# Head-pair stacks 2 to 7 of two self-attentions taken through a DRAM scratch, and a maxima split moved to GpSimd

### What does this kernel compute?

```python
x = LN(x + L0_attn(x))         # causal self-attention, 16 heads of 8, scores times rel_emb[clip(|i-j|,0,16)]
x = LN(x + L0_xattn(x, ctx))   # 16 query heads, one key/value head of 8
x = LN(x + L0_ffn(x))          # h = x + attention(LN(x)); h + moe(LN(h)): full self-attention, 16 heads of 8
x = LN(x + L1_attn(x)); x = LN(x + L1_xattn(x, ctx)); x = LN(x + L1_ffn(x))

scores = einsum('bhqd,bhkd->bhqk', q, k) / sqrt(8)   # both touched attentions
out = einsum('bhqk,bhkd->bhqd', softmax(scores), v)
```

### What was edited?

The stacks of pairs 0 and 1 are made as before. For pairs 2 to 7, SyncE stores rows of the parts to a DRAM scratch, in the order of the products, and loads them back into place in `QS` and `KS`, in two rounds (pairs 2 and 3, then 4 to 7). A round is 14 stores, a wait for all of them, and 4 loads for each pair (8, then 16). Four more transfers lay the last 8 rows of each half from constant tiles. In the full attention the eight small operations that split the maxima of a group go from VectorE to GpSimd.

```diff
+LATE_PAIRS = (range(2, 4), range(4, PAIRS))
+def keep_rows(sp, kept, w, part, products, pairs, src, stored):
+    rows = slice(pairs[0] * 2 * HD8, (pairs[-1] + 1) * 2 * HD8)
+    for product in range(PRODUCTS)[products[part]]:
+        sp.dma_start(kept[w, product, rows, :], src[rows, part, :]).then_inc(stored, 16)
+def lay_rows(sp, kept, w, dst, pairs, laid):
+    for u in pairs:
+        for head in range(2):
+            at = (2 * u + head) * HD8
+            sp.dma_start(dst[head * HROWS:head * HROWS + MAXROW, u, :], kept[w, :, at:at + HD8, :]).then_inc(laid, 16)
+def lay_last_rows(sp, dst, src, laid):
+    for head in range(2):
+        sp.dma_start(dst[head * HROWS + MAXROW:(head + 1) * HROWS, 2:, :], ...).then_inc(laid, 16)
+def lay_stacks(c, sp, kept, QS, KS, PARTS, KEY_TAIL, ready, stored, laid, tails):
+    lay_last_rows(sp, QS, c.NOUGHT, tails)
+    lay_last_rows(sp, KS, KEY_TAIL, tails)
+    for r, pairs in enumerate(LATE_PAIRS):
+        for part in range(NPART):
+            for w, products in enumerate((QUERY_PRODUCTS, KEY_PRODUCTS)):
+                if r == 0:
+                    ready(part, w)
+                keep_rows(sp, kept, w, part, products, pairs, PARTS[:, w], stored)
+        sp.wait_ge(stored, 16 * 2 * PRODUCTS * (r + 1))
+        for w, stack in enumerate((QS, KS)):
+            lay_rows(sp, kept, w, stack, pairs, laid[r])
 # narrow_causal_attention
+                lay_stacks(c, sp, kept, QS, KS, PARTS, c.NOUGHT, ready, s_stored, laid, s_tails)
                 early(sp)
 ...
-                    pe.wait_ge(s_qout, n // 2 + 1)
-                    pe.wait_ge(s_kout, n // 2 + 1)
+                    if n < 4:
+                        pe.wait_ge(s_qout, n // 2 + 1)
+                        pe.wait_ge(s_kout, n // 2 + 1)
+                    elif pair == 0 and n in (4, 8):
+                        wait_stacks(pe, laid, s_tails, n // 4 - 1)
 ...
-                        if pair and n + 2 < PAIRS:
-                            stack_keys(n + 2)
-                        if pair == 0 and n + 2 < PAIRS:
-                            queries(n + 2)
 ...
-                        if pair == 0 and n + 2 < PAIRS:
-                            queries_out(n + 2)
-                    if n + 2 < PAIRS:
-                        keys_out(n + 2)
 # narrow_full_attention
+                lay_stacks(c, sp, kept, QS, KS, PARTS, c.KEYTAIL, ready, s_stored, laid, s_tails)
                 operands.lay_parts(sp)
                 for t in range(GROUPS):
                     sp.wait_ge(s_nm, t + 1)
 ...
+                    elif u in (1, 2) and i == 0:
+                        wait_stacks(pe, laid, s_tails, u - 1)
 ...
-                    if i in (0, 3) and t + 2 < GROUPS:
-                        queries(2 * t + 4 + i // 3)
-                    if i in (2, 5) and t + 2 < GROUPS:
-                        keys(2 * t + 4 + i // 5)
 ...
-                def split_maxima(u):      # VectorE
 ...
+                msplit = Chain(s_msplit)  # the same eight operations on nc.gpsimd
+                for u in range(GROUPS):
+                    nm = NM[:, u % 2, :, :]
+                    pool.wait_ge(s_max, TILES * (u + 1))
 ...
```

More of the change, by code:

```diff
@@ L96, in __init__ @@
         self.NOUGHT = self.sb("NOUGHT", [P, S], BF16)
+        self.KEYTAIL = self.sb("KEYTAIL", [HROWS - MAXROW, S], BF16)
         self.ps_s = ctx.enter_context(nc.psum_tensor("ps_s", [P, 4, 512], F32))
@@ L164, in _ @@
                 nc.gpsimd.memset(c.NOUGHT[:, :], 0.0)
+                nc.gpsimd.memset(c.KEYTAIL[:, :], 0.0).then_inc(made, 1)
                 make_line(pool)
+                pool.wait_ge(made, 3)
+                nc.gpsimd.memset(c.KEYTAIL[0:NPART, :], 1.0)
             @block.tensor
@@ L309, in replicate, with wait_stacks @@
     return mm
+def keep_rows(sp, kept, w, part, products, pairs, src, stored):
[9 more added lines that the diff above has]
+    for head in range(2):
+        sp.dma_start(dst[head * HROWS + MAXROW:(head + 1) * HROWS, 2:, :],
+                     src[0:HROWS - MAXROW, :].rearrange("p (a s) -> p a s", a=1).broadcast_to(
+                         [HROWS - MAXROW, PAIRS - 2, S])).then_inc(laid, 16)
+def lay_stacks(c, sp, kept, QS, KS, PARTS, KEY_TAIL, ready, stored, laid, tails):
[10 more added lines that the diff above has]
+            lay_rows(sp, kept, w, stack, pairs, laid[r])
+def wait_stacks(engine, laid, tails, r):
+    engine.wait_ge(laid[r], 16 * 2 * 2 * len(LATE_PAIRS[r]))
+    engine.wait_ge(tails, 16 * 4)
 def keep_clock(c, bank, n):
@@ L395, in wait, with narrow_causal_attention @@
         engine.wait_ge(self.loaded, 16 * 3)
-def narrow_causal_attention(c, tag, weights, early):
+def narrow_causal_attention(c, tag, weights, early, kept):
     nc = c.nc
@@ L421, in narrow_causal_attention @@
         (s_mask, s_ones, s_tab, s_proj, s_part, s_less, s_v, s_vout, s_q, s_k, s_qout, s_kout,
-         scores, maxed, exped, turned, out_dve, out_act, products, s_ct, s_ftr, s_rden, s_ctx, s_rel) = (
+         scores, maxed, exped, turned, out_dve, out_act, products, s_ct, s_ftr, s_rden, s_ctx, s_rel,
+         s_stored, s_laid1, s_laid2, s_tails) = (
             c.sem(f"{tag}_{n}") for n in
             ("mask", "ones", "tab", "proj", "part", "less", "v", "vout", "q", "k", "qout", "kout",
-             "scores", "maxed", "exped", "turned", "out_dve", "out_act", "products", "ct", "ftr", "rden", "ctx", "rel"))
+             "scores", "maxed", "exped", "turned", "out_dve", "out_act", "products", "ct", "ftr", "rden", "ctx", "rel",
+             "stored", "laid1", "laid2", "tails"))
         full = [FULL[:, w, :] for w in range(2)]
@@ L428, in narrow_causal_attention @@
         keys = lambda qt: (qt + 1) * P
+        laid = (s_laid1, s_laid2)
         def stack_bank(first, u):
@@ L435, in _, with ready @@
             def _(sp):
+                def ready(part, w):
+                    if part < 2:
+                        sp.wait_ge(s_part, 2 * part + w + 1)
+                    else:
+                        sp.wait_ge(s_less, 2 + w + 1)
+                lay_stacks(c, sp, kept, QS, KS, PARTS, c.NOUGHT, ready, s_stored, laid, s_tails)
                 early(sp)
+                for r in range(2):
+                    wait_stacks(sp, laid, s_tails, r)
             @block.gpsimd
@@ L453, in queries @@
                 def queries(u):
-                    if u > 1:
-                        pe.wait_ge(s_qout, 2)
-                        pe.wait_ge(s_kout, u)
                     replicate(c, parts[0], c.SELQ, u, stack_bank(FIRST_Q, u)).then_inc(s_q, 1)
                 def stack_keys(u):
-                    if u >= 2:
-                        pe.wait_ge(s_qout, u + 1)
                     replicate(c, parts[1], c.SELK, u, stack_bank(FIRST_K, u)).then_inc(s_k, 1)
                 def score_pair(n, pair):
-                    pe.wait_ge(s_qout, n // 2 + 1)
-                    pe.wait_ge(s_kout, n // 2 + 1)
+                    if n < 4:
[3 more added lines that the diff above has]
+                        wait_stacks(pe, laid, s_tails, n // 4 - 1)
                     if n:
@@ L1067, in wait_parts, with narrow_full_attention @@
         sp.wait_ge(self.stored, 16 * NPART)
-def narrow_full_attention(c, tag, weights, operands):
+def narrow_full_attention(c, tag, weights, operands, kept):
     nc = c.nc
@@ L1111, in narrow_full_attention @@
          s_nt, s_nm, s_row, s_st, s_exp, s_pv, s_ct, s_ctt, s_rden, s_ctx, s_t1, s_c1, s_o, s_xb, s_fq, s_tile, s_inner, s_stat,
-         s_stats, s_rstd, s_n, s_t2) = (
+         s_stats, s_rstd, s_n, s_t2, s_stored, s_laid1, s_laid2, s_tails) = (
             c.sem(f"{tag}_{n}") for n in
@@ L1115, in narrow_full_attention @@
              "msplit", "nt", "nm", "row", "st", "exp", "pv", "ct", "ctt", "rden", "ctx", "t1", "c1", "o", "xb", "fq", "tile",
-             "inner", "stat", "stats", "rstd", "n", "t2"))
+             "inner", "stat", "stats", "rstd", "n", "t2", "stored", "laid1", "laid2", "tails"))
         w_all = 16 * NarrowWeights.LOADS
@@ L1123, in shared_uses @@
         def shared_uses():
-            order = [(w, u) for u in (2, 3) for w in "qk"] + [("n", 0)]
+            order = [("n", 0)]
             for t in range(GROUPS):
-                for u in (2 * t + 4, 2 * t + 5):
-                    if u < PAIRS:
-                        order += [("q", u), ("k", u)]
                 if t:
@@ L1142, in shared_bank_free @@
                 kind, n = user_before[use]
-                emptied = {"q": s_qout, "k": s_kout, "n": s_nm, "t": s_ctx}[kind]
+                emptied = {"n": s_nm, "t": s_ctx}[kind]
                 pe.wait_ge(emptied, n + 1)
@@ L1151, in _ @@
                     sp.wait_ge(s_nm, t + 1)
+                    if t == 1:
+                        sp.wait_ge(s_tails, 16 * 4)
                     for e in range(2):
@@ L1166, in _ @@
                     weights.BO[:, :].rearrange("p (a d) -> p a d", a=1).broadcast_to([P, QT, P]), ALU.add).then_inc(s_xb, 1)
```

(53 more changed lines are left out.)

### Where does the old version spend its time?

How to read it: one execution, slowest core, us unless ns; L and a number is a source line. 1 busy time by engine, 2 the same in 40 slices (tenths; PEclk the granted TensorE clock), 3 DMA queues, 4 the chain that set the end, 5 groups by cost and what they waited for, 6 DMA issues and landing times. The chain is left out here.

```text
span 435.1 us, 6669 instructions; the slowest of 8 cores (433.9 to 435.1 us)
## 1 busy us (share of the span) xinstructions
PE 375.6 (86%) x2312; PEld 215.6 (50%) x2312; DVE 255.6 (59%) x780; ACT 225.9 (52%) x472; POOL 71.7 (16%) x85
## 2 busy tenths in 40 slices
PE   4899999789987879877759999964999999887994
PEld 2354555434563441122134767662456556536794
DVE  5886785336855688895044242436676766255554
ACT  2587889148845335668725433401675766013521
POOL 7000000250033000000028980005000000023001
PEclk9999999899989997999996999995999999999999
DMA  3430000067800000000006000001810000000000
GB/s 60 92 28 1 2 2 2 0 176 154 253 3 1 0 3 1 3 3 3 0 0 194 0 2 0 2 0 41 241 46 1 2 2 0 2 0 2 0 2 12
DMA packets 26267, 14.48 MB, mean 33 GB/s; under 512 B 10925, under 2 KB 24314, under 8 KB 26234
## 3 DMA queue, kind: packets, MB, share of 16 engines
q1 hardware_dynamic: 25802, 13.86, 13.0%
q10 hardware_dynamic: 432, 0.20, 0.2%
HBM read 13.79 MB, written 0.13 MB: 32 GB/s over the span
## 5 line engine op out<-in xcount | busy, mean ns | idle before, releaser
L1374 DVE TENSOR_REDUCE c_NM<-ps_s 128x1 f32<-128x512 f32 x64 | 40.7, 683 | 6.2 <-PE ps_s L1192 6.1
L618 DVE CUSTOM_DVE_ANT_0 a_PR<-ps_s,a_TAB 128x128 f32<-128x128 f32 (+1 forms) x64 | 28.8, 487 | 11.6 <-PE ps_s L476 11.1
L555 ACT ACTIVATE a_PR<-a_PR,a_NM 128x128 f32<-128x128 f32 (+1 forms) x64 | 31.6, 555 | 2.2 <-DVE a_NM L624 2.2
L2287 PEld LDWEIGHTS ps_t<-expert_weights,f_HT 128*128 128x128 f32 x256 | 29.7, 192 | 3.3 <-issue 3.3
L2346 DVE SCALAR_TENSOR_TENSOR X<-ps_t,GATE,X 128x128 f32<-128x128 f32 x32 | 9.0, 344 | 37.0 <-PE ps_t L2287 37.0
L2322 ACT ACTIVATE f_HT<-ps_s,small_L_ffn_b 128x512 f32<-128x512 f32 x26 | 18.0, 691 | 23.5 <-PE ps_s L2261 23.5
L2287 PE MATMUL ps_t<-expert_weights,f_HT 128*128 128x128 f32 x256 | 29.7, 275 | 0.0
L2399 POOL TENSOR_SCALAR BH<-DIST 128x640 f32<-128x640 f32 x16 | 29.2, 1837 | 0.7
L1313 ACT ACTIVATE c_PT<-ps_t 128x512 f32<-128x512 f32 x42 | 23.9, 602 | 7.4 <-PE ps_t L1210 5.5
L2261 PE MATMUL ps_s<-XT,expert_weights 128*128 128x512 f32 x52 | 26.9, 652 | 0.0
L491 PE MATMUL ps_t<-ident,a_PR 128*128 128x128 f32 x160 | 25.4, 282 | 1.3 <-DVE a_PT L609 0.4
(11 more groups left out here) (418 smaller groups left out, 762.5 us busy)
## 6 DMA issues: line engine op xcount, KB each, us to landing
expert_weights<-in_L_ffn_w SPq DMA_DIRECT2D x16, 256.0 KB, 6.7
expert_weights<-in_L_ffn_w SPq DMA_DIRECT2D x24, 128.0 KB, 3.3
small_L_ffn_b<-in_L_ffn_b SPq DMA_DIRECT2D x1, 512.0 KB, 5.7
e_Wk<-in_L_xattn_Wk SPq DMA_DIRECT2D x1, 512.0 KB, 4.5
e_Wv<-in_L_xattn_Wv SPq DMA_DIRECT2D x1, 512.0 KB, 5.8
e_Wq<-in_L_xattn_Wq SPq DMA_DIRECT2D x1, 512.0 KB, 7.3
e_Wo<-in_L_xattn_Wo SPq DMA_DIRECT2D x1, 512.0 KB, 8.0
d_Wq<-in_L_attn_Wq SPq DMA_DIRECT2D x1, 512.0 KB, 5.5
```

The costliest lines, as they stand in the source:

```text
L555: nc.scalar.activation(PR[:, n % (LEAD + 1), qt, 0:k], PR[:, n % (LEAD + 1), qt, 0:k], ACT.Exp, bias=NM[:, n % (LEAD + 1), qt:qt + 1]).the ...
L618: rel.inc(nc.vector.tensor_tensor_reduce(out=PR[:, n % (LEAD + 1), qt, 0:k], in0=c.ps_s[:, qt, 0:k], in1=TAB[:, QT * P - k:], scale=1.0, s ...
L1374: nc.vector.tensor_reduce(NM[:, u % 2, j, qt:qt + 1], MBANKS[m % 3], AX.X, ALU.max, negate=True).then_inc(s_max, 1)
L2287: mm = nc.tensor.matmul(c.ps_t[:, e % 2, q * P:(q + 1) * P], HT[:, e % 2, ch, q * P:(q + 1) * P], w.W2[:, e, ch, :], start=(ch == 0), stop ...
```

### How fast was the old version?

| | before |
|---|---|
| median of 3 runs | 441.24 us |
| the profiled execution's own time | 436.83 us |
| its span, slowest core (core 1) | 435.1 us (433.9 to 435.1 over the cores) |
| PE / DVE / ACT / POOL busy | 86% / 59% / 52% / 16% |
| causal attention (block a), first matmul to last value product | about 9 to 77 us |
| full attention (block c) | about 134 to 222 us |
| issue to landing, transfers of 64 KB | 1.6 to 2.9 us |

### What was expected?

Engines were taken to run near their common limit (PE in causal, DVE in full attention), with additions on SyncE's queue. Causal gain about 1 us, full net loss about 2: 441.2 - 1 + 2 = 442.2 us, range 435 to 452.

### What happened to the run time?

The kernel now needs 4.0% more time.

The changed kernel took 459.74 us (median of 4 runs, 458.27 to 460.15) against 441.62 us of before beside it: 18.1 us more, a ratio of 1.0405, 95% interval 1.0375 to 1.0435. Times in this document leave out executions in which a die ran slow at a lower clock.

What follows compares the result with a forecast made beforehand.

Steps and rivals of the forecast that it cites:

- Selector matmuls and copies leave both blocks, and what they leave is faster: Both attentions: 36 selector matmuls, 6 ScalarE and 6 VectorE copies leave each; full attention's loop takes 32 us against 37.
- An issue takes 0.47 us, so 52 are 24.4 us: SyncE's in-order queue, causal attention: each transfer issue takes 0.47 us with its gap, so 52 issues take 24.4 us.
- Three landings in the causal attention take 7 us: Causal attention's scratch transfers: a landing takes 2 to 2.5 us, three together 7 us.
- The last stacks arrive near 43 us, 2 us before head 8's old place: Causal attention: last stacks arrive near 43 us, before head 8's first score at 44.96 us; gain about 1 us.
- What comes after head 8 keeps its pace: Causal attention: work after head 8's first score keeps its pace, with waits costing a little more.
- The maxima's rows queue behind both rounds, so the first score by key is 6 us later: Full attention: the maxima's transfer waits for both rounds' issues, moving the first score by key to about 170.5 us.
- The move of the split to GpSimd has no term of its own in the sum: Full attention: moving the split of the maxima to GpSimd was given no separate gain or loss.
- The opposite error, 0.6 us an issue, gives about 453 us: SyncE's queue: issues slower than assumed, 0.6 us each, would give about 453 us; no chance of its own given.

### Why was the prediction wrong?

The prediction was 442.2 us, about no change. The kernel took 459.74 us, 18.1 us more than the 441.62 us of before. The main cause of the loss is the time in which SyncE's one queue issues the 52 transfers of each attention. The last stacks and the maxima's rows behind them are late by it, and TensorE waited 8.7 us in the causal attention and 19.8 us in the full one. With the same bytes read back in 8 loads instead of 24 (all issued in 3.3 us instead of 18.2) the kernel took 431.45 us against 438.42 of before beside it, 7 us less; with 24 loads of a simpler form (0.43 to 0.54 us each) it took 444.38 us against 438.49.

- *Selector matmuls and copies leave both blocks, and what they leave is faster.* Right. From the first score by key to the last split of maxima the full attention's loop was forecast at 32 us in place of 37; it took 30.6. To the last score by key it became 6.8 us shorter (51.6 to 44.8 us). With the scratch read back in 8 loads the kernel ended 7 us sooner than before: the gain can reach the end.
- *An issue takes 0.47 us, so 52 are 24.4 us.* This is the step that failed. The figure was read from the loads of weights and biases that the queue made before (0.90 us for two bias columns), and used for transfers of another form. A load from the scratch, 7 blocks of 8 rows, takes 0.71 us plus the gap, 0.76 us; the stores took 0.48 to 0.69 us. In the causal attention that is 17.1 us of stores and 18.2 of loads, 35.3 us in all. The page before already had longer issues on this queue: the maxima's rows, 1.62 us for two.
- *Three landings in the causal attention take 7 us.* They took less: the gaps were 1.2 and 1.5 us behind the stores and 1.9 us behind the last load, 4.6 us. In the full attention, where 2 to 2.5 us were assumed for each, the gaps behind the stores were 2.9 and 3.1 us.
- *The last stacks arrive near 43 us, 2 us before head 8's old place.* Head 8, the first to need them, began at 51.23 us, 6.3 us after its old place at 44.96. The issues took 10.9 us more than forecast (35.3 against 24.4) and the landings 2.4 us less, 8.5 us in all, and there were only 2 us to spare.
- *What comes after head 8 keeps its pace.* Wrong by 2.9 us: the granted clock had fallen to 0.50 in the wait and came back about 7 us after it, and these heads took 27.2 us instead of 24.2. The prediction gave the clock 1 us in the full attention and no figure in the causal one.
- *The maxima's rows queue behind both rounds, so the first score by key is 6 us later.* The mechanism was right and the size was not: it was 16.7 us later, counted from the parts. Both rounds were to be issued in 28.8 us and took 39.6, from the first store to the last load. Issuing those rows from ScalarE started the scores 17 us sooner or more, but then TensorE stood 10 us for the second round of stacks, and the last score by key came only 2 us sooner (medians of the eight cores, 232.0 for 234.1 us); the kernel took 456.03 us against 438.42 of before beside it: taking the rows out of the queue does not mend it.
- *The move of the split to GpSimd has no term of its own in the sum.* That held: alone it gave 439.08 us against 438.42 us (ratio 0.9956 to 1.0035), with casts of 196 ns for 174.
- *"The opposite error, 0.6 us an issue, gives about 453 us."* The way to the loss was named, with the right sign, and the range ended at 452, just short of it. The mean was 0.68 us in the causal attention. Carried on at the same slope (10.8 us for 0.13 us an issue), 0.68 gives about 460 us, an estimate whose closeness is partly luck: the 2.9 us of the causal attention at the low clock and what was lost behind both attentions are not in it.

The sum by the traces, slowest core against slowest core: +9.2 us in the causal attention, +16.7 and -6.8 us in the full one, 19.1 us, and 4.2 us more in unchanged work behind them (1.6 to 4.4 us on the eight cores), at a lower clock on the slowest; why is open. The full attention's part is also measured alone: with the causal attention put back the kernel took 446.29 us against 438.42, 7.9 us, and there the work behind took what it took before (218.6 to 219.1 us). From the changed kernel (ratio to before 1.0405) the simpler form of the 24 loads leads to 1.0129, and their smaller number to 0.9793; the new order of the scratch, which both share and which made the first round's stores slower, was not tried alone. Nor was the same work spread over the queues of two engines.

The Trainium skill (DMA: Bandwidth & Descriptors, section "Issuing engines are not separate DMA queues") says that issuing from several engines saves only the sequencer's time to initiate a transfer, "which is usually small relative to the DMA itself". Here the trace differs: issuing a 56 KB load took 0.71 us, and in the wait of the causal attention the DMA share was 0.26 while the queue issued without a pause.

### What carries over to other kernels?

Cost a chain of transfers by the issue time of the same form of transfer on the same queue, and multiply it by their number before looking at their bytes; a stretch where the queue issues back to back while the DMA share is low is bound by it. Where a scratch in DRAM is the way round an engine, lay it out so that the read back needs few and plain transfers, even if some stores become slower; with few and large loads the wait that is left is their landing. Where two consumers hang on one late queue, moving one past it helps only up to the other's wait.

### What did the runs show of the hardware?

- The issue of one transfer on SyncE's queue: 0.43 us for plain weight loads, 0.71 us for 7 by 8 rows of 1 KB, 0.42 us (median) for 56 rows of 1 KB from one piece, and 0.39 to 0.45 us for 56 rows of two or four stacks. Four times the bytes did not make an issue longer.
- Stores of 32 rows to 8-row runs took 0.63 to 0.69 us an issue, against 0.48 to 0.53 us in the plain layout. Stores of 64 rows took 0.62 to 0.69 us in the plain layout and 0.62 to 0.63 us to 8-row runs.
- Two issues on ScalarE's queue took 1.5 us of ScalarE's program.
- After 8.7 us without a matmul, the clock was 0.50 for about 7 us of nearly full PE work. With the merged loads it was 0.50 from 42 to 46 us, behind a wait of 2.8 us.
- The Trainium skill (DMA: Bandwidth & Descriptors, section "Why a DMA increments its semaphore by 16 and not by 1") has a transfer run on the largest number of engines up to 16 that divides the slowest dimension (other than 1) of both sides. No run here shows the engines of one transfer.
